# The mean of a channel norm as a centring product of TensorE, in an eight-core two-block kernel

**Trace summary.** One profiled execution on the slowest core, in us unless ns is written; L12 is line 12 of the kernel. 1 busy time (PEld: TensorE's weight loads), 2 busy tenths in 40 slices (PEclk: granted clock), 3 DMA queues, 4 the chain that ended last, 5 costly groups with the idle time before them and its releaser, 6 DMA issues. The chain is left out here.

```text
span 647.4 us, 8195 instructions; the slowest of 8 cores (639.2 to 647.4 us)
## 1 busy us (share of the span) xinstructions
PE 560.5 (87%) x3032; PEld 379.0 (59%) x3032; DVE 360.5 (56%) x540; ACT 284.6 (44%) x479; POOL 180.0 (28%) x153
## 2 busy tenths in 40 slices
PE   4999999996787469978678799999889588999997
PEld 1585757574554235545456689999634245666663
DVE  0047695959454631464755257975255738596553
ACT  3638485744253236656256222221024246454442
POOL 0023040506455554550400378974000000000000
PEclk9969999998595559989699899999989889999999
DMA  7991473001000140001516699440000037628820
GB/s 215 330 330 47 142 194 119 13 6 38 1 1 1 31 133 1 33 0 52 177 50 211 205 251 289 155 131 1 1 1 1 1 87 215 216 81 223 292 82 32
DMA packets 31723, 70.99 MB, mean 110 GB/s; under 512 B 5836, under 2 KB 18636, under 8 KB 29212
## 3 DMA queue, kind: packets, MB, share of 16 engines
q1 hardware_dynamic: 31492, 69.95, 35.8%
q0 software_dynamic: 192, 0.53, 0.3%
HBM read 56.21 MB, written 14.26 MB: 109 GB/s over the span
## 5 line engine op out<-in xcount | busy, mean ns | idle before, releaser
L1398 POOL TENSOR_TENSOR c_weight<-dw,pw 128x512 f32<-128x512 f32 x48 | 65.8, 1385 | 59.3 <-POOLq L2079 43.3
L1847 ACT ACTIVATE k_query<-d_ps,k_mb 128x512 f32<-128x512 f32 x64 | 43.4, 687 | 50.7 <-PE d_ps L1759 50.5
L1770 PE MATMUL d_ps<-patches 128*128 128x512 f32 x128 | 64.8, 592 | 0.0
L1979 DVE TENSOR_TENSOR patches<-k_query,by_columns 128x512 f32<-128x512 f32 x64 | 43.5, 690 | 36.5 <-PE d_ps L1770 30.3
L1430 PE MATMUL c_ps<-c_weight,patches 128*128 128x128 f32 x384 | 53.4, 275 | 0.0
L1430 PEld LDWEIGHTS c_ps<-c_weight,patches 128*128 128x128 f32 x384 | 48.1, 192 | 0.9 <-POOL c_weight L1398 0.8
L1757 PE MATMUL d_ps<-d_tnh,k_w1h 128*128 128x512 f32 x64 | 47.3, 739 | 0.6 <-ACT k_query L1847 0.6
L1016 PE MATMUL b_ps<-b_hid,w2s 128*128 128x512 f32 x64 | 36.0, 647 | 0.0
L1006 PE MATMUL b_ps<-b_tnh,w1h 128*128 128x512 f32 x32 | 21.0, 655 | 14.9 <-POOL b_tnl L1185 12.0
L558 POOL TENSOR_TENSOR by_columns<-patches,l_rp 128x1024 f32<-128x1024 f32 x4 | 10.3, 2569 | 80.2 <-DVE l_prod L706 42.4
L1110 ACT ACTIVATE b_hid<-b_ps,w1s 128x512 f32<-128x512 f32 x32 | 21.6, 685 | 16.3 <-PE b_ps L1008 15.6
(11 more groups left out here) (352 smaller groups left out, 1321.0 us busy)
## 6 DMA issues: line engine op xcount, KB each, us to landing
by_columns<-scratch_gates SPq DMA_DIRECT2D x32, 512.0 KB, 8.6
images<-in_xr SPq DMA_DIRECT2D x8, 1024.0 KB, 14.4
patches<-in_xr SPq DMA_DIRECT2D x8, 1024.0 KB, 17.7
patches<-scratch_qkv SPq DMA_DIRECT2D x8, 512.0 KB, 6.7
scratch_qkv<-b_qkv SPq DMA_DIRECT2D x4, 768.0 KB
images<-in_x SPq DMA_DIRECT2D x1, 2048.0 KB, 10.1
scratch_x<-images SPq DMA_DIRECT2D x4, 512.0 KB, 7.5
k_X<-scratch_x SPq DMA_DIRECT2D x4, 512.0 KB, 10.8
```

The lines of the kernel that those rows point to most:

```text
L1398: nc.gpsimd.tensor_tensor(weight[g % WEIGHTS][:, :, :].rearrange("p t (q c f) -> p (t q) c f", c=GC, f=PH), taps, mix, ALU.mult).then_inc( ...
L1770: nc.tensor.matmul(moe_bank(c), w2[:, e, :], scaled[n % HIDS][:, :], start=False, stop=(e == E - 1)).then_inc(moe_pe, 1)
L1847: nc.scalar.activation(hid[n % HIDS][:, :], hid_bank(n), ACT.Gelu, bias=b1[:, n % E:n % E + 1]).then_inc(hid_done, 1)
L1979: nc.vector.tensor_tensor(scaled[n % HIDS][:, :], hid[n % HIDS][:, :], buf[k][:, n % 2 * CH:(n % 2 + 1) * CH], ALU.mult).then_inc(scaled_d ...
```

**Timings so far.**

| | before |
|---|---|
| median of 3 runs | 651.04 us (650.36 to 652.89) |
| profiled execution, its own time | 649.02 us |
| its span on the slowest core, core 0 | 647.4 us |
| spans of the 8 cores | 639.2 to 647.4 us |
| granted TensorE clock by core | 0.907 to 0.922 |
| busy share on core 0: TensorE, VectorE, ScalarE, GpSimd | 87%, 56%, 44%, 28% |
| first and last record of the feed-forward part's second products | 237.4 and 308.9 us |
| first record behind the barrier, on GpSimd | 365.13 us |

**Reference program.**

```python
def _ln_c(v, eps=1e-06):                       # over the channels, axis 1
    m = jnp.mean(v, axis=1, keepdims=True)
    s = jnp.var(v, axis=1, keepdims=True)
    return (v - m) / jnp.sqrt(s + eps)

t = t + _L0_ffn_ref(_ln_t(t), ...)             # ends in a layer norm of its own ("var1")
x = _from_tokens(t, x)                         # x2: the sum of both
x = x + _L1_conv_ref(_ln_c(x), ...)            # this norm ("mean", "var2"), then qkv, conv, attention
```

**Modification.** The mean as a sum of its own goes. A product with the matrix I - 1/128 gives each chunk's centred values in bank 4 or 5, at the slots of CENTRE. ScalarE copies them to SBUF and squares them from PSUM. The casts and the centring products share the two banks in the order of on_bank. The third quarter's last variance is summed and spread one slot earlier, and the last quarter's two sums of x2 are made on VectorE instead of GpSimd.

```diff
-    STAT = [{"var1": 13 + 8 * q, "mean": 19 + 8 * q, "var2": 21 + 8 * q} for q in range(QUARTERS - 2)]
-    STAT += [{"var1": 29, "mean": 35, "var2": 38}, {"var1": 34, "mean": 37, "var2": 39}]
-
-    CAST = [{"var1": 3, "mean": 1, "var2": 4}] * (QUARTERS - 2) + [{"var1": 3, "mean": 1, "var2": 3}, {"var1": 2, "mean": 1, "var2": 3}]
+    STAT = [{"var1": 13 + 8 * q, "var2": 21 + 8 * q} for q in range(QUARTERS - 2)] + [{"var1": 29, "var2": 37}, {"var1": 34, "var2": 39}]
+
+    CAST = [{"var1": 3, "var2": 4}] * (QUARTERS - 2) + [{"var1": 3, "var2": 3}, {"var1": 2, "var2": 3}]
+    CENTRE = (18, 19, 26, 27, 35, 36, 38, 38)
...
+    on_bank = [sorted([(CENTRE[c], 1, "centre", c, 0) for c in range(p, NCH, PER)] +
+                      [(cast_slot[k], 0, "cast", PER * q + p, PER * k + p + 1) for k, (_, q, _) in enumerate(stats)]) for p in range(PER)]
...
+        centre_pe, centring = sem("centre_pe"), spare[:, 2208:2336]
...
+                def bank_free(entry):
+
+                    uses = on_bank[entry[3] % PER]
+                    before = uses[:uses.index(entry)]
+                    if before:
+                        _, _, kind, c, count = before[-1]
+                        if kind == "centre":
+                            pe.wait_ge(squared["var2"], c + 1)
+                        else:
+                            pe.wait_ge(applied, count)
+
+                def centre(c):
+                    if c == 0:
+                        pe.wait_ge(const_loaded, 16 * len(consts))
+                    pe.wait_ge(x2_done, c + 1)
+                    bank_free((CENTRE[c], 1, "centre", c, 0))
+                    nc.tensor.matmul(cast_bank(c), centring, x(c), start=True, stop=True).then_inc(centre_pe, 1)
...
                     for at in casts_at(slot):
                         cast(at[0])
+                    for c in range(NCH):
+                        if CENTRE[c] == slot:
+                            centre(c)
                     for at in product_at(slot):
                         product(*at)
...
                     else:
-                        act.wait_ge(applied, PER * index[c // PER, "mean"] + c % PER + 1)
+                        act.wait_ge(centre_pe, c + 1)
+                        nc.scalar.activation(tn(c), cast_bank(c), ACT.Copy)
...
-                    nc.scalar.activation(square[kind][c % PER][:, :], tn(c), ACT.Square).then_inc(squared[kind], 1)
+                    nc.scalar.activation(square[kind][c % PER][:, :], tn(c) if kind == "var1" else cast_bank(c), ACT.Square).then_inc(squared[kind], 1)
...
-                            if kind == "var1":
+                            if kind == "var1" and c < 6:
                                 add(c)
...
-                        src, op = (x(c), ALU.subtract) if kind == "mean" else (tn(c), ALU.mult)
-                        nc.vector.tensor_tensor(tn(c), src, cast_bank(c), op).then_inc(applied, 1)
+                        nc.vector.tensor_tensor(tn(c), tn(c), cast_bank(c), ALU.mult).then_inc(applied, 1)
+
+                def add_normed(c):
+                    dve.wait_ge(moved, c + 1)
+                    dve.wait_ge(x2_done, c)
+                    dve.wait_ge(applied, PER * index[c // PER, "var1"] + c % PER + 1)
+                    nc.vector.tensor_tensor(x(c), x(c), tn(c), ALU.add).then_inc(x2_done, 1)
...
                         apply(k, q, kind)
+                        if (q, kind) == (3, "var1"):
+                            add_normed(6)
+                            add_normed(7)
```

More of the change, by code:

```diff
@@ L882, in phase_ffn0 @@
     assert all(cast_slot[k] <= cast_slot[k + 1] for k in range(len(stats) - 1))
-    variances = [sum(kind != "mean" for _, _, kind in stats[:k + 1]) for k in range(len(stats))]
+    on_bank = [sorted([(CENTRE[c], 1, "centre", c, 0) for c in range(p, NCH, PER)] +
+                      [(cast_slot[k], 0, "cast", PER * q + p, PER * k + p + 1) for k, (_, q, _) in enumerate(stats)]) for p in range(PER)]
     with ExitStack() as ctx:
@@ L915, in phase_ffn0 @@
         borders_done, patches_loaded, moved_dve = sem("borders_done"), [sem(f"patches{q}_loaded") for q in range(QUARTERS)], sem("moved_dve")
-        consts = [(ones[:, :], "tile_ones"), (minus_high[:, :], "minus_high"), (back32[:, :, :], "group_back"), (gb[:, :], "gb"), (ident[:, :], "ident")]
+        consts = [(ones[:, :], "tile_ones"), (minus_high[:, :], "minus_high"), (back32[:, :, :], "group_back"), (gb[:, :], "gb"), (ident[:, :], "ident"), (centring, "centring")]
         SETS = 3
@@ L1019, in stat @@
                 def stat(k, q, kind):
[L1021 to L1024, removed]
+                    pe.wait_ge(squared[kind], PER * q + PER)
                     if k == 0:
@@ L1030, in stat @@
                     for g in range(2 * PER):
-                        src = x(PER * q + g // 2) if kind == "mean" else square[kind][g // 2][:, :]
-                        last = nc.tensor.matmul(stat_bank(k)[on(g), :], ones[:, 16:48], group(src, g % 2), start=True, stop=True)
+                        last = nc.tensor.matmul(stat_bank(k)[on(g), :], ones[:, 16:48], group(square[kind][g // 2][:, :], g % 2), start=True, stop=True)
                     last.then_inc(stat_pe, 1)
+                def bank_free(entry):
[13 more added lines that the diff above has]
+                    nc.tensor.matmul(cast_bank(c), centring, x(c), start=True, stop=True).then_inc(centre_pe, 1)
                 def cast(k):
@@ L1040, in cast @@
                     for n in range(PER):
-                        if k:
-                            pe.wait_ge(applied, PER * k + n - 1)
+                        bank_free((cast_slot[k], 0, "cast", PER * stats[k][1] + n, PER * k + n + 1))
                         for e in range(2):
@@ L1166, in _ @@
                     for k, q, kind in stats_at(slot):
[L1167 to L1172, removed]
+                        deviations(k, kind)
+                    for c in range(NCH):
+                        if CENTRE[c] == slot:
+                            square_of("var2", c)
                     c, i = divmod(slot - LAG, UPS)
@@ L1236, in join @@
                 def join(k, kind):
-                    if kind == "mean":
-                        dve.wait_ge(stat_pe, k + 1)
                     if k >= ROWS:
                         dve.wait_ge(cast_pe, PER * (k - ROWS + 1))
-                    src = stat_bank(k) if kind == "mean" else rstd[k % ROWS][:, :]
-                    if kind != "mean":
-                        dve.wait_ge(inverted, variances[k])
+                    src = rstd[k % ROWS][:, :]
+                    dve.wait_ge(inverted, k + 1)
                     nc.vector.tensor_copy(high[k % ROWS][:, :], src).then_inc(high_done, 1)
@@ L1249, in join @@
                     last.then_inc(joined, 1)
-                    if kind == "mean":
-                        dve.wait_ge(joined, k + 1)
-                        dve.sem_inc(stat_read, 1)
                 def apply(k, q, kind):
@@ L1290, in _ @@
                     for k, q, kind in stats_at(slot, INVERT):
-                        if kind != "mean":
-                            invert(k)
+                        invert(k)
                     for k, q, kind in casts_at(slot):
```

**Effect.** The edit cost 1.2% of the run time.

The changed kernel took 656.9 us (median of 4 runs, 655.83 to 661.12) against 650.7 us (4 runs, 646.91 to 652.89): ratio 1.0121, 95% interval 1.0086 to 1.0157. The medians are 6.2 us apart; the forecast was slower, 655 us.

A forecast was written before the change was run, and what follows sets the result against it. No engine is full; a slot-ordered chain through TensorE, ScalarE and VectorE up to the barrier sets the end. Costs of 5 us less about 1 us saved give +4 us; expected 655 us, range 650 to 659.5.

The forecast's parts named there:

- TensorE gains nothing: First block's feed-forward part: a mean's sum and cast cost TensorE 1.9 us a quarter, the two products replacing them 2.2 us.
- The last quarter's first cast waits about 2 us for the bank: Behind the last hidden unit: chunk 4's centred values hold its bank, so it starts near 319.7 instead of 317.59.
- Four ScalarE passes instead of two squares add 1.2 us: Before the last variance: ScalarE has four passes where two squares took 1.15 us, about 1.2 us more.
- the removed waits give back about 1 us: Stretch up to the barrier: the removed casts and the waits between them save about 1 us against 5 us of costs.
- The rival: Last two quarters: they waited for the mean's round trip; variances come 3 us sooner, time 648 us; no separate chance given.
- The early cast, moved one slot up, costs about 2 us: Third quarter's last cast still awaits the fourth's reciprocal; work now behind it adds about 2 us until the product at 340.45.
- The sum, +4 us: Stretch behind the last hidden unit: 5 us of costs against about 1 us saved, +4 us in all.
- the barrier passes it on: At the barrier where the convolution starts: the +4 us of the stretch before it is passed on.

**Why the kernel became slower, and where the forecast was right.**

The main cause is the order of the work around two casts, not the centring product. A cast is the TensorE product that spreads a variance over all partitions; the tail is the stretch from the end of the hidden units to the copy of the finished key-value product, 54.83 us before and 61.09 us after (mean of eight cores).

The cast of the third quarter's last variance was moved one slot up, ahead of a q/k/v product and a transposition, while it still waited for a reciprocal that comes no sooner. With this cast alone put back the kernel takes 652.87 us, ratio to the kernel before 1.0053 instead of 1.0121, and the tail 56.88 us. The same move made alone in the kernel before costs 2.88 us of tail, ratio 1.0043 (1.0013 to 1.0072). And a centring product holds the bank that another cast needs until ScalarE squares it, behind other work: with the square moved ahead the kernel takes 653.62 us, ratio 1.0065, and the tail 58.64 us. With both undone the kernel takes 648.81 us, ratio to the kernel before 1.0006 (0.9981 to 1.0031), with the centring product still in it.

Point by point:

- *TensorE gains nothing (1.9 us of sum and cast a quarter against 2.2 us of products).* Right. The products took 10.2 us for the eight chunks, 2.55 us a quarter, the sums and casts they replaced 6.9 us, 1.7 us a quarter, and the hidden units end at 307.8 us as at 308.0 us before.
- *The last quarter's first cast waits about 2 us for the bank.* Right. On the profiled core it stood idle for 2.25 us behind the square. With the square ahead, the last reciprocal comes 27.32 - 25.15 = 2.2 us sooner. The Trainium skill, "Perfetto Trace Analysis", section "Matmuls", says that independent groups should rotate through PSUM banks so that one group's evacuation overlaps the next group's matmuls. The trace agrees: the cast and the centring product shared a bank here, and the cast stood 2.25 us.
- *Four ScalarE passes instead of two squares add 1.2 us, and the removed waits give back about 1 us.* Nearly right in sum. The passes take 337.37 - 335.31 = 2.06 us on the profiled core after, against 1.15 us on that of before, 0.9 us more. With both orders mended the last reciprocal comes 24.89 us after the hidden units, 24.75 us before, so the mean's round trip was worth about what the passes cost; it was not measured by itself. The rival, that the variances come 3 us sooner without it, falls.
- *The early cast, moved one slot up, costs about 2 us.* This term was mis-sized: from the last reciprocal to the last apply it is 10.35 us instead of 6.49 us, 3.9 us more. Two microseconds is about the cost of the order alone, at full clock. The forecast left out the clock: with the work ahead of it gone, the wait grows from 2.02 to 3.59 us, and the product and the transposition behind it then run near the lower of the two levels (1.2 of 2.4 GHz; granted 0.57 of full speed from 337.4 to 349.3 us on the profiled core). In the kernel before, the early cast alone adds 3.35 us to this stretch (9.84 us); with TensorE kept busy through the wait by idle products, at a clock of 1.00, it adds 1.85 us. So the order costs 1.85 us and the clock 1.5 us there. In the changed kernel the two were not taken apart, and the 1.75 us by which the idle products shortened the tail did not show in the kernel's time (653.28 us with them, 653.05 us without).
- *The sum, +4 us.* The tail grew by 6.26 us, the median by 6.2 us: the direction and the path were right. The sum fell short by 2.3 us, and 1.9 us of that is the early cast. That the barrier passes it on held: the tail's growth is the kernel's.

On the clock: behind the wait of 3.59 us the records of a product of 512 columns start 0.43 us apart, and with the engine kept busy 0.23 us. The Trainium skill, "TensorE: Matmul & The Clock Gate", section "What's actually happening", names two states, half rate for an idle engine and full rate for a busy one; the rows agree.

Two things were not tried. The last quarter's two sums on VectorE instead of GpSimd were not undone alone. And whether the copy on ScalarE could be spared, so that the mended order would gain something over the kernel before, stays open.

**What to carry to other kernels.**

A wait placed too early cost twice here. TensorE takes its work in program order, so the work that used to fill the wait stood behind it, and the engine came out of the longer wait at half clock. Before moving an instruction up a slot, ask what it waits for and what it will stand ahead of; here the awaited reciprocal came no sooner, and the move only lost. And a new user of a shared PSUM bank brings its reader's queue along: look at what stands ahead of that reader, not at the 0.6 us that it takes.

**What the runs showed of the hardware.**

The length of a wait alone did not settle the clock. In the kernel before, TensorE idled 2.02 us ahead of the third quarter's last cast and went on at full clock on all eight cores (1.00 from 337 to 344 us on the profiled one). With that cast put back in the changed kernel the wait was again 2.02 us on every core, but on three of them the product behind it ran at half clock (on the profiled core its records start at 340.47, 340.90 and 341.33, 0.43 us apart instead of 0.23 us). What settled it, these runs do not show.

What a half clock costs depended on where it fell. On those three cores the stretch from the last reciprocal to the last apply took 7.04 to 7.22 us, against 6.47 to 6.65 us on the other five, where that product ran at full clock. With the cast moved up in the kernel before, the half clock behind the wait cost 1.4 us in this stretch on seven cores and 2.2 us on the eighth (9.7 to 9.8 and 10.54 us, against 8.34 us at full clock). With both orders mended, seven cores ran the product ahead of the wait at half clock (records up to 0.43 us apart): the wait shrank to between 0.60 and 0.95 us, the clock behind it was 1.00, and the stretch took the 6.5 us of the kernel before. The eighth ran that product at full clock, waited 2.02 us, went on at half clock, and took 7.55 us.
